# Swapped rows of the first pair by matmul, values dealt out over the first maxima, and joined phase borders in an attention and expert kernel

**Profile.** How to read it: one execution, slowest core, us unless ns; L and a number is a source line. 1 busy time by engine, 2 the same in 40 slices (tenths; PEclk the granted TensorE clock), 3 DMA queues, 4 the chain that set the end, 5 groups by cost and what they waited for, 6 DMA issues and landing times. The chain is left out here.

```text
span 3810.7 us, 77724 instructions
## 1 busy us (share of the span) xinstructions
PE 3726.0 (98%) x24340; PEld 2374.1 (62%) x24340; DVE 3381.8 (89%) x4656; ACT 2812.0 (74%) x4075; POOL 859.1 (23%) x796
## 2 busy tenths in 40 slices
PE   7979999999999999999999999999999999999999
PEld 5744444444444444444444444444499999999999
DVE  8869999999999999999999999999777777777699
ACT  5757878787787878778877878787766666666555
POOL 2204544520000000000000000000166666666500
PEclk9989999999999999999999999999999999999999
DMA  7964555544344444444343444443366666666697
GB/s 267 355 242 129 174 159 159 163 136 138 116 138 124 137 126 131 132 122 138 115 139 118 137 126 137 126 133 107 114 210 217 218 216 218 219 217 219 216 368 271
DMA packets 397301, 659.74 MB, mean 173 GB/s; under 512 B 140142, under 2 KB 288751, under 8 KB 361137
## 3 DMA queue, kind: packets, MB, share of 16 engines
q1 hardware_dynamic: 349344, 447.75, 37.6%
q0 software_dynamic: 45200, 208.52, 15.7%
q10 hardware_dynamic: 2688, 2.63, 0.2%
HBM read 453.07 MB, written 138.81 MB: 155 GB/s over the span
## 5 line engine op out<-in xcount | busy, mean ns | idle before, releaser
L1123 ACT ACTIVATE at_ex<-at_st 128x1024 f32<-128x1024 f32 x1024 | 1047.1, 1023 | 120.3 <-PE at_st L1291 100.7
L1304 PE MATMUL at_pv<-at_ex,at_v 128*64 128x512 f32 x4096 | 994.1, 606 | 0.0
L1146 ACT ACTIVATE at_fr<-at_fr 128x512 f32<-128x512 f32 x1024 | 600.0, 586 | 345.5 <-PE at_fr L1314 293.1
L974 DVE TENSOR_REDUCE at_mx<-at_fr 128x1 f32<-128x512 f32 x1024 | 703.3, 687 | 130.0 <-PE at_fr L1311 75.2
L985 DVE TENSOR_TENSOR at_sum<-at_sum,at_ex 128x1024 f32<-128x1024 f32 x512 | 624.9, 1220 | 12.5 <-ACT at_ex L1123 1.4
L1589 POOL DMA_INDIRECT seam_stage<-in_w,keep_widx x142 | 139.1, 979 | 1942.1 <-DVE at_rotk L950 1866.7
L1304 PEld LDWEIGHTS at_pv<-at_ex,at_v 128*64 128x64 f32 x4096 | 249.1, 136 | 510.6 <-issue 495.3
L1314 PE MATMUL at_fr<-at_kfar,at_qh 64*128 64x512 f32 x1024 | 467.1, 456 | 19.0 <-DVE at_mx L974 11.0
L1311 PE MATMUL at_fr<-at_kdif,at_qh 64*128 64x512 f32 x1024 | 472.4, 461 | 2.7 <-DVE at_mx L974 2.4
L1311 PEld LDWEIGHTS at_fr<-at_kdif,at_qh 64*128 64x128 f32 x1024 | 188.4, 184 | 417.8 <-issue 410.8
L1781 PE MATMUL ex_h<-ex_xT,ex_w 128*128 128x256 f32 x3408 | 422.3, 284 | 4.2 <-issue 4.2
(11 more groups left out here) (183 smaller groups left out, 5638.6 us busy)
## 6 DMA issues: line engine op xcount, KB each, us to landing
at_cq<-scr_c SPq DMA_DIRECT2D x62, 1024.0 KB, 6.4
at_ck<-scr_c SPq DMA_DIRECT2D x62, 1024.0 KB
scr_v<-pj_v SPq DMA_DIRECT2D x64, 512.0 KB, 7.0
at_v<-scr_v SPq DMA_DIRECT2D x64, 512.0 KB, 7.0
mid_rec<-scr_rec SPq DMA_DIRECT2D x256, 128.0 KB
scr_o<-mid_oT SPq DMA_DIRECT2D x64, 512.0 KB, 4.1
at_swpq<-at_rawq SPq DMA_DIRECT2D x124, 256.0 KB, 6.2
at_swpk<-at_rawk SPq DMA_DIRECT2D x124, 256.0 KB, 6.5
```

The costliest lines, as they stand in the source:

```text
L974: e.reduce_max(mx[k // QB][:, h * QB + k % QB:h * QB + k % QB + 1], fr[h][:, :], AX.X).then_inc(s_tr[h], 1)
L1123: e.activation(ex[k][:, :, :], st[u % 2][:, :, :], ACT.Exp, scale=SCALE).then_inc(s_exp, 1)
L1146: e.activation(fr[h][:, :], fr[h][:, :], ACT.Relu).then_inc(s_pos[h], 1)
L1304: mm = e.matmul(pv[n][rows[h], :], v[i.u][:, kt, rows[h]], ex[kt][:, h, :], start=(kt == 0), stop=(kt == KT - 1))
```

**Starting point.**

| what | value |
|---|---|
| time, median of 3 runs | 3813.0 us |
| the profiled execution | 3812.24 us, span 3810.7 us |
| PE (TensorE) busy | 3726.0 us, 98% of the span |
| DVE (VectorE) busy | 3381.8 us, 89% |
| ACT (ScalarE) busy | 2812.0 us, 74% |
| POOL (GpSimd) busy | 859.1 us, 23% |
| mean granted TensorE clock | 0.992 of full speed |
| PE, 40 slices of 95 us, in tenths | 7979999999999999999999999999999999999999 |
| bytes moved | 659.74 MB, mean 173 GB/s |

**Reference program.**

```python
x = L0_attn_x                                    # (8, 1024, 256), float32
xn = _layernorm(x)
s = attention(xn)   # 16 heads of 64; low-rank q, k, v projections; result @ w_out.T + xn
g = _silu(experts(xn))                           # + xn inside experts
return x + s * g

# attention, per batch:
h = layernorm(xn) * ln_scale + ln_bias
c_q, c_kv = h @ w_down_q.T, h @ w_down_kv.T      # 128 wide each
q, k, v = c_q @ w_up_q.T, c_kv @ w_up_k.T, c_kv @ w_up_v.T
# rotary, all 64 dimensions of a head:
e, o = xr[..., 0::2], xr[..., 1::2]
rot = stack([e * cos - o * sin, e * sin + o * cos], -1)
attn = softmax(q k^T / 8); out = attn @ v

# experts: 8 of them, the best 2 per token, capacity 2561 tokens each
h = _silu(einsum('ech,ehf->ecf', buf, w1)); out_buf = einsum('ecf,efh->ech', h, w2)
combined = sum over the two of (pair_out * k_probs)
```

**Patch.**

- First pair: the swapped rows of Q and K are no longer made by a DMA. GpSimd copies the first pair's weights with neighbouring columns exchanged into the space of a key tile; TensorE multiplies by them into two PSUM banks that the router had (`swapped_halves`), and ScalarE copies the banks out (`swapped_copies`). The second pair's swap DMAs are issued by SyncE instead of ScalarE.
- Two of the last batch's values stay ahead of the first half step; the other six are dealt out over the first six half steps (before: six ahead of them, two in the first step). The turns of the second pair, the low parts and the routing steps are placed anew between the maxima.
- First experts: the transposes of the second group and their copies come ahead of the first group's products. For the last pair the DMA of the negated maxima is issued one group earlier.
- Experts to combine: the last group's output is copied out and scattered in two halves; the attention output of batch 1 is loaded before the border; the first two tiles of the combine stage (`READY`) are multiplied before the border, in PSUM tiles that both stages share; the first load of expert output is cut in two; the last store is cut in two.

```diff
...
SCALE = 1.0 / 8.0
+READY = 2
 BEFORE_W10 = 7936
...
+        def logits_taken(e):
+            e.wait_ge(s_lgd, NBATCH)
+
...
         s_swp = [sem(f"swp{x}") for x in "qk"]
+        s_turned = sem("turned")
+        paired = [kdif[0][:, 2 * x * P:2 * (x + 1) * P].rearrange("p (l m o) -> p l m o", l=2, o=2) for x in range(2)]
         s_prod = [sem(f"prod{x}") for x in "qk"]
...
                     pj_value(t)
-                    if t == 2:
+                    if t < 2:
+                        swap_rows(At(0, 1), t)
+                    if t == 1:
                         pj_compressed()
...
             def prologue():
-                e.memset(zeros[:, :], 0.0).then_inc(s_blank, 1)
-                e.wait_ge(s_blank, 1)
+                for x in (Q, K):
+                    e.wait_ge(s_ld[x][0], 32)
+                    whole = w[x][0][:, :, :].bitcast(F32).rearrange("p l (m o) -> p l m o", o=2)
+                    for o in range(2):
+                        e.tensor_copy(paired[x][:, :, :, o], whole[:, :, :, 1 - o]).then_inc(s_made, 1)
+                e.memset(zeros[:, :], 0.0).then_inc(s_made, 1)
+                e.wait_ge(s_made, 5)
...
                 turn_cos(first, Q)
-                e.memset(one_row[:, :].bitcast(F32), 0.0).then_inc(s_init, 1)
-                e.wait_ge(s_init, 1)
-                for h in range(2):
-                    r = rows[h].start
-                    last = e.memset(one_row[r:r + 1, :].bitcast(F32), 1.0)
-                last.then_inc(s_init, 1)
                 turn_sin(first, Q)
...
                 key_steps(first)
+                e.memset(one_row[:, :].bitcast(F32), 0.0).then_inc(s_init, 1)
+                e.wait_ge(s_init, 1)
+                for h in range(2):
+                    r = rows[h].start
+                    last = e.memset(one_row[r:r + 1, :].bitcast(F32), 1.0)
+                last.then_inc(s_init, 1)
                 for k in range(6):
...
                     if k == 1:
-                        low(first, Q)
+                        turn_cos(second, Q)
                     if k == 2:
                         turn_sin(second, Q)
-                    if k in (3, 5):
+                    if k == 3:
+                        turn_cos(second, K)
+                    if k == 4:
+                        turn_add(second, K)
+                    if k == 5:
                         next(choice)
-                    if k == 4:
+                    maximum(first, k, 0, s_y)
+                    if k == 0:
+                        low(first, Q)
+                    if k == 1:
                         low(first, K)
-                    maximum(first, k, 0, s_y)
-                    if k == 1:
-                        turn_cos(second, Q)
                     if k == 2:
                         turn_add(second, Q)
-                    if k >= 3:
+                    if k == 3:
+                        turn_sin(second, K)
+                    if k == 4:
                         next(choice)
-                turn_cos(second, K)
-                turn_sin(second, K)
-                turn_add(second, K)
+                for _ in range(3):
+                    next(choice)
...
-                def swap_rows(j, x):
-                    e.wait_ge(s_raw[x], j.n(2, 2))
-                    for o in range(2):
-                        e.dma_start(swp[x][o:P:2, :], raw[x][1 - o:P:2, :]).then_inc(s_swp[x], 16)
+                def swapped_copies(x):
+                    for n in range(NH2):
+                        e.wait_ge(s_turned, 2 * x + n + 1)
+                        e.activation(swp[x][:, bank[n]], fr[n][:, :], ACT.Copy).then_inc(s_swp[x], 16)
...
                 copies(first, Q)
-                swap_rows(first, Q)
+                swapped_copies(Q)
+                copies(first, K)
+                swapped_copies(K)
                 pj_value(0)
-                copies(first, K)
-                swap_rows(first, K)
-                pj_value(1)
-                pj_value(2)
                 high(first, Q)
                 copies(second, Q)
-                swap_rows(second, Q)
-                pj_value(3)
+                pj_value(1)
                 far_keys(first)
                 copies(second, K)
-                swap_rows(second, K)
-                pj_value(4)
-                pj_value(5)
                 for k in range(6):
                     gain(first, k, 0, s_x)
-                    if k == 0:
-                        pj_value(6)
-                    if k == 1:
-                        high(first, K)
+                    if k < 3:
+                        pj_value(2 * k + 2)
                     if k == 4:
...
                     if k == 0:
-                        pj_value(7)
+                        high(first, K)
+                    if k < 3:
+                        pj_value(2 * k + 3)
                     if k == 4:
...
                     exps(i, 2 * g)
-                    if g == 3:
+                    if g == 3 and more:
                         max_rows(i, 1)
...
                         negate(i, 1)
+                        if not more:
+                            max_rows(i, 1)
                     if g in (5, 7) and ahead >= 3:
...
+                def swapped_halves(x):
+                    e.wait_ge(s_made, 2 * x + 2)
+                    for n in range(NH2):
+                        if x == K:
+                            e.wait_ge(s_swp[Q], 16 * (n + 1))
+                        for ws, cs in PASSES:
+                            mm = e.matmul(fr[n][:, :], paired[x][:, ws, :, :].rearrange("p m o -> p (m o)"), c[x][:, cs, bank[n]], start=(ws + cs == 0), stop=(ws == 1))
+                        mm.then_inc(s_turned, 1)
+
                 both_halves(first, Q)
+                pj["logits_taken"](e)
+                swapped_halves(Q)
+                both_halves(first, K, (s_raw[Q], 1))
+                swapped_halves(K)
                 pj_value(0)
-                both_halves(first, K, (s_raw[Q], 1))
+                both_halves(second, Q, (s_raw[K], 1))
                 pj_value(1)
-                pj_value(2)
-                both_halves(second, Q, (s_raw[K], 1))
-                pj_value(3)
-                pj_value(4)
                 both_halves(second, K, (s_raw[Q], 3))
-                pj_value(5)
                 for k in range(6):
                     step_x((first, k), (first, k - 1) if k else None)
-                    if k == 0:
-                        pj_value(6)
-                    if k in (1, 2):
+                    if k < 3:
+                        pj_value(2 * k + 2)
+                    if k in (3, 4):
                         next(choice)
...
                     step_y(first, k)
-                    if k == 0:
-                        pj_value(7)
-                    if k in (1, 2):
+                    if k < 3:
+                        pj_value(2 * k + 3)
+                    if k in (3, 4):
                         next(choice)
...
             for k in range(2):
+                e.wait_ge(seam["ol"], 2 * k + 2)
+                e.dma_start(stage[0][:, :].rearrange("p (r s) -> p r s", r=HP)[:, :, k * 2 * P:(k + 1) * 2 * P],
+                            scr["o"].rearrange("(b r) p s -> b p r s", r=HP)[1, :, :, k * 2 * P:(k + 1) * 2 * P]).then_inc(seam["o"][k], 16)
+            for k in range(2):
                 e.wait_ge(seam["x"][k], 16)
...
                 for c in range(GT):
+                    if g == GROUPS - 1 and c:
+                        e.wait_ge(s_oe, GROUPS + 1)
                     e.indirect_dma_start(out=scr["eo"], out_offset=bass.IndirectOffsetOnAxis(ap=slots[:, g * GT + c:g * GT + c + 1], axis=0),
...
                 one = a.next(1)
+                if first:
+                    turned(one)
                 low1(one, 0)
...
                     hidden(a, j)
-                turned(one)
+                if not first:
+                    turned(one)
                 low1(one, 1)
...
                 e.wait_ge(seam["oh"], q + 1)
-                e.tensor_tensor(out=lo, in0=src, in1=hi.bitcast(F32), op=ALU.subtract)
+                e.tensor_tensor(out=lo, in0=src, in1=hi.bitcast(F32), op=ALU.subtract).then_inc(seam["ol"], 1)
...
                 low(q)
-            outputs(last)
+                if q == 2:
+                    e.wait_ge(s_o, GROUPS)
+                    wait(e, s_os[last.u], last.same(16 * GT))
+                    e.tensor_copy(out[last.u][:, 0, :], po[:, 0, 0:D]).then_inc(s_oe, 1)
+            e.wait_ge(s_o, GROUPS + 1)
+            e.tensor_copy(out[last.u][:, 1, :], po[:, 1, 0:D]).then_inc(s_oe, 1)
             for q in range(TB // 2, TB):
...
-            def down(a):
+            def down(a, halves=False):
                 q = a.u
...
                                           start=(hh + ws + f == 0), stop=(hh == 1 and f == NF - 1))
+                    if halves and c == 0:
+                        mm.then_inc(s_o, 1)
                 mm.then_inc(s_o, 1)
...
```

(56 more changed lines are left out.)

**Effect.** New time over old: 0.9956, so close to no change.

The changed kernel takes 3794.6 us (median of five runs, 3791.11 to 3797.71), the kernel before 3811.89 us in the same comparison: a ratio of 0.9956, 95% interval 0.9944 to 0.9969. The profiled execution has a span of 3793.0 us, 17.7 us less than before.

What follows compares the result with a forecast made beforehand. VectorE was taken to set the time at attention's start and in the combine stage. Gains of 10 (attention's start), 1 (attention to experts) and 7 us (experts to combine) made 18, cut to 17: 3796 us, range 3788 to 3805.

Steps and rivals of the forecast that it cites:

- VectorE bounds the combine stage, and its start and early waits set the end: Experts to combine: VectorE, busy 20.00 of 20 us, ends the stage by its start plus its work; 7 us gained.
- a sooner start: Experts to combine: tiles multiplied ahead, sooner and smaller loads and a split scatter start VectorE 3 us sooner.
- some 4 us of early waits: Start of the combine stage: the same edits take away most of some 4 us of VectorE's early waits.
- 0.5 us for the last store: End of the combine stage: the smaller last store gives 0.5 us.
- Of 12.3 us of waits at attention's start, 10 come back: Attention's start: of VectorE's waits for swap DMA and first maximum, 10 us return; the rest goes to values stretching half steps.
- VectorE's 25 us behind the first maximum: Attention's start: VectorE's work from 231.67 to 256.89 us, almost without a gap, stays the same after the change.
- The swapped products pay for themselves: Attention's start: they remove the swap DMA's wait (4.94 us) for six extra products and two half-tile copies per Q and K.
- About 1 us at the border from attention to experts: Attention to experts: earlier transposes and the earlier DMA of maxima together give about 1 us.
- 1 us off for shared DMA queues: Whole sum: 18 us cut to 17 because the loads share the DMA queues at a share of 1.08.
- The way to the other side: values that starve the maxima, and loads that delay the last scatters, at 3816 us: Attention's start and combine: both give nothing, and added products and copies cost a few microseconds, at 3816 us.

**Why the prediction was right.**

The forecast was 3796 us, in a range of 3788 to 3805, and the kernel takes 3794.6 us. The sum came out partly by luck: the 10 us at attention's start were 4.6, and the missing 5.4 us came back from a border that gave 2 us more than forecast, from a term of 1 us off that did not show, and from the stretches between attention's first scores and the second expert group's products, which gave 5.2 us in place of 1; other stretches took back 1.3 us. Of the 5.2 us, 1.5 to 2.1 us go with a clock that happened not to fall in the profiled execution.

The main cause of the measured 17 us is the border from experts to combine: from the copy of the last expert group but one to the end of the span it takes 201.4 us with the change and 210.5 before, 9.1 us less, and with that border alone put back 210.7 us again and the kernel 3801.29 us (0.9977 of the kernel before, against 0.9956 with it). Five traces of kernels that have this border as changed agree within 0.3 us on this stretch.

- **VectorE bounds the combine stage, and its start and early waits set the end.** Right, and somewhat too small. The prediction had 3 us for a sooner start, most of some 4 us of early waits and 0.5 us for the last store, and counted 7. The traces have 2.58, 5.71 and 0.82, together 9.1. The early waits were the term that was too small: before, they were 1.18, 0.99, 2.10 and 1.28 us, 5.55 together, and 0.3 us is left of them. The largest part is the two tiles multiplied ahead: without them the kernel took 3797.08 us (0.9969 of the kernel before) and its span was 5.1 us longer, for VectorE then waited 5.50 us for its first tile's products and 1.58 and 1.11 us for the next two. The other 4 us are not divided by a run; the waits of 2.10 and 1.28 us, for copies of attention's output that came late, are gone in that kernel too, which points to the load moved ahead of the border. The two tiles do two things: TensorE has a lead, and it doesn't slow down. No run separates them. Where it stood still for 8.25 us, the first products behind ran at a granted clock of 0.50 (1.2 GHz), 22 in 5 us; with the two tiles between, it was 1.00 and 44. The page "TensorE: Matmul & The Clock Gate" of the Trainium skill, section "HAM oscillation — how this bites in real kernels", says that a wait for data can drop the engine to its lower clock so that the next work starts slow. The trace agrees, with the 0.50, though what TensorE waited for here was the start of the stage.
- **Of 12.3 us of waits at attention's start, 10 come back.** This is the step that failed. From attention's first product to its first scores it took 47.88 us before and 43.26 after, 4.6 us less. The waits went as forecast (4.94 us for the swap DMA to none, 7.37 us for the first maximum to 0.95), so that the first maximum came 13.73 us behind attention's first product in place of 25.89, 12.2 us sooner. The maxima that share their time with the six values wait about 0.2 us each. But from the first maximum to the first scores it took 29.53 us in place of 21.99, and 7.5 of the 12.2 us were lost again. What the prediction overlooked is what TensorE would now reach sooner than its data: the third pair's projection comes near 236 us, and its query weights are loaded only behind the stores of all values, at 236.58 us. TensorE waited 4.79 us for them and VectorE, behind it, 6.40 us. With that load alone moved ahead, the stretch took 37.21 us, 10.7 less than before, and the kernel 3785.54 us (0.9936 of the kernel before). So the size was right for the waits removed, and a new wait took 6.05 us, more than half of it. The prediction also read VectorE's 25 us behind the first maximum as work almost without a gap; the trace before has waits of 4 us in it, 2.41 us the longest.
- **The swapped products pay for themselves.** Right, where it was tried, in the kernel with that load moved ahead. With the swap made by DMA again, the stretch took 43.97 us in place of 37.21 and the kernel 0.9960 of the kernel before in place of 0.9936. With the load late, no run tells what they are worth.
- **About 1 us at the border from attention to experts.** Right in kind, and perhaps small; the times don't decide it. In the changed kernel's trace the second group's products came 1.49 us nearer, but no run put the sooner transposes back alone, and over the longer stretch from the first expert transposes to the copy of the last group but one it takes 861.1 us before and 858.1 to 860.5 in the seven traces that have them. The sooner DMA of the maxima is worth 0.4 to 1 us: with it put back the kernel took 0.9958 of the kernel before, which is no difference from 0.9956, and the stretch behind the last maxima 16.93 us, against 15.97 to 16.58 us in five kernels that had it early. A further 1.5 to 2.1 us in the changed kernel's trace (14.50 us) goes with a clock that did not fall in that one execution, while it fell in five others with the same edit.
- **1 us off for shared DMA queues.** Not seen: at a DMA share of 1.08 VectorE was busy 5.00 of 5 us, as before. No run isolates it.
- **The way to the other side: values that starve the maxima, and loads that delay the last scatters, at 3816 us.** It didn't happen: the values did not starve the maxima, and the combine stage's engines started 13.9 us after the copy of the last group but one (3591.65 to 3605.51), against 15.0 us before (3600.24 to 3615.25), so the last scatters didn't hold the stage back for longer than before.

What stays open: in stretches that no edit touches, the eight traces differ by 2 to 3 us (2465.1 to 2467.7 us from attention's first scores to the last pair's transposed maxima), so terms of 1 or 2 us are not settled by one trace.

**What to carry to other kernels.**

When work at a border is moved up, list for each engine what it will reach next and when that data is sent: here a small load of weights, queued behind a wait for something unrelated, cost 6 us (43.26 against 37.21), and a reorder of one load returned them. Where one block of work must wait for another to finish whole, look for a few tiles that can be done before it: they fill the wait, give the following engine a lead, and keep TensorE's clock up. Compare two traces by stretches between common marks, and check a stretch's difference in a third trace before an edit is given the credit.

**What the runs showed that I had not expected.**

A few hundredths of a microsecond of waiting can go with 2 us of time. Six traces have the same code at the end of the last pair. TensorE stood still for 2.41 us in one, and the granted clock stayed at 1.00 behind it; it stood 2.49 us in another, and the clock fell to 0.50 within the first products behind; in the other four it stood 2.55 to 3.02 us, and the products started slow. The stretch took 14.50 us in the first and 15.97 to 16.58 us in the others. Whether the length of the wait decides this, six traces don't show. And one DMA's wait can stop engines that don't use its data: with the swap made by DMA, TensorE stood still for 6.85 us behind ScalarE's copies of another pair, so the products that replaced it were worth 6.76 us, more than the DMA's wait of 6.17 us there or of 4.94 us before.
